# First layer and router of a four-layer block kernel ordered by halves of the batches

## The diff under test

The lists of all engines are put in another order. The first layer's attention is computed for batches 0 and 1 first; their residual, layer norm and router come before the output projection of batches 2 and 3. The steps run half by half: shared and gated steps of the first half, then shared and gated steps of the second. The layer norm, router and choice of the second half stand inside the loop of the first half. GpSimd's pieces 2 and 3 of the low weights stand inside its loop, behind step 1; ScalarE's copies for them stand ahead of its loop. The key blocks of the second layer are made by VectorE in the loop and no longer by GpSimd. Some PSUM banks are placed anew.

```diff
-        POS1 = OPEN1 + 9
-        SIM1 = 24
+        LN1, LOGITS1, CHOOSE1 = [6, 8], 11, 12
+        POS1 = 20
+        SIM1 = 30
+        KBLK1 = STEPS1 + 3
...
 # GpSimd
             rsqrt(0)
-            for k in range(4):
-                low_weights(k)
-            rsqrt(1)
-
-            for b in range(B):
+            low_weights(0)
+            rsqrt(1, [0, 1])
+            low_states(0)
+            low_states(1)
+            low_weights(1)
             for i in range(2 * STEPS1):
                 pool.wait_ge(sig["h_hi"], i + 1)
                 if i >= 3:
                     pool.wait_ge(sig["hg_used"], i - 2)
-                mid = H1 if i < OPEN1 else Hg
+                mid = H1 if shared1(i) else Hg
                 tt(Hlo[i % 3], mid[:, i % 2, :], Hhi[i % 3].bitcast(F32), ALU.subtract).then_inc(sig["h_lo"], 1)
+                if i == SHARED1 - 1:
+                    low_weights(2)
+                    low_weights(3)
+                    rsqrt(1, [2, 3])
+                if i in LN1:
+                    low_states(2 + LN1.index(i))
...
 # TensorE
+            def attn0():
+                queries0(0)
+                queries0(1)
+                values_kv0()
+                queries0(2)
+                queries0(3)
+                queries0_transpose(0)
+                queries0_transpose(1)
+                keys_values24()
+                attend0(0)
+                attend0(1)
+                o_transpose(0, 0)
+                o_transpose(0, 1)
+                o_project(0, 0, w("wp0"), row0[:, 3, :])
+                o_project(0, 1, w("wp0"), row0[:, 3, :])
+                queries0_transpose(2)
+                queries0_transpose(3)
+                attend0(2)
+                attend0(3)
+                ln_T(1, 0)
+                ln_T(1, 1)
+                router1(0)
+                o_transpose(0, 2)
+                o_transpose(0, 3)
+                o_project(0, 2, w("wp0"), row0[:, 3, :])
+                o_project(0, 3, w("wp0"), row0[:, 3, :])
...
-                        hf, m = step1(i)
+                        hf, m = divmod(i, STEPS1)
...
+                        if i == SHARED1:
+                            pe.wait_ge(sig["spread_set"], len(CUT1) - 1)
                         if m == SHARED1:
                             pe.wait_ge(sig["gT_set"], hf + 1)
+                        if i in LN1:
+                            ln_T(1, 2 + LN1.index(i))
+                        if i == LOGITS1:
+                            router1(1)
...
-                    if i == OPEN1 - 1:
+                    if i == SHARED1 - 1:
                         positions1(0)
                         gates_transpose(0)
...
 # ScalarE, ahead of and in its loop over the steps
+            exp_router1(0)
...
+            o_out(0, 2)
+            o_out(0, 3)
+            for k in range(4):
+                spread(k)
+            for k in (2, 3):
+                high_weights(k, 0)
+                high_weights(k, 1)
             for i in range(2 * STEPS1 + 1):
                 if i < 2 * STEPS1:
                     act.wait_ge(sig["mA"], i + 1)
...
                     A(H1[:, i % 2, :], PS[:, 6 + i % 2, :], ACT.Gelu_apprx_tanh).then_inc(sig["h1"], 1)
                 if i >= 1:
...
                     copy(Hhi[(i - 1) % 3], mid[:, (i - 1) % 2, :]).then_inc(sig["h_hi"], 1)
+                if i in LN1:
+                    ln_out(1, 2 + LN1.index(i))
+                if i == LOGITS1:
+                    exp_router1(1)
...
 # VectorE
             for part in range(5):
                 choose(0, part)
-            for part in range(3):
+            for part in range(2):
                 weigh(0, part)
+            residual(0, 2)
+            residual(0, 3)
+            weigh(0, 2)
             gates_out(0)
             experts1()
...
 # VectorE, experts1
+                    if i in (2, 3):
+                        ln_norm(1, i)
+                    if 0 <= i - CHOOSE1 < 5:
+                        choose(1, i - CHOOSE1)
+                    if 5 <= i - CHOOSE1 < 7:
+                        weigh(1, i - CHOOSE1 - 5)
+                    if i >= KBLK1 and (i - KBLK1) % 2 == 0 and i < KBLK1 + 2 * B:
+                        key_block2((i - KBLK1) // 2)
```

More of the change, by code:

```diff
@@ L121, in flamingo_blocks @@
         red2 = sb("red2", [P, 2, 2 * H])
+        qmax = sb("q_max", [P, 2, 2 * H])
         kT = sb("kT", [P, 2, B * KEYS])
@@ L243, in flamingo_blocks @@
         SHARED1 = SH0 // P
-        OPEN1 = 2 * SHARED1
-        HALF1 = SHARED1 + STEPS1
+        HALF1 = STEPS1
         ATT = [0, 2, 4]
-        KV0 = [3, 4, 5, 7]
+        KV0 = [0, 1, 4, 5]
         CUT1 = [0, 9, 18, 27, STEPS1]
@@ L291, in due, with shared1, gated1 @@
             return b if rest == 0 and 0 <= b < B else None
[L293 to L302, removed]
+        def shared1(i):
+            return i % STEPS1 < SHARED1
+        def gated1(i):
+            hf, m = divmod(i, STEPS1)
+            return hf * (STEPS1 - SHARED1) + max(0, m + 1 - SHARED1)
         def turn_bank(s, b):
+            if s == 1 and b >= 2:
+                return 2 * b - 3
             return {0: 6, 0.5: 4, 1: 6}.get(s, 0) + b % 2
@@ L321, in obank @@
         def obank(s, b):
-            return {1: b // 2, 3: b, 5: b}.get(s, b % 2)
+            return {0: (0, 1, 1, 3)[b], 1: b // 2, 3: b, 5: b}.get(s, b % 2)
         def ubank(s, u):
@@ L429, in _ @@
             pool.wait_ge(sig["xe_used"], UNITS3)
-            key_blocks(4)
+            key_blocks4()
             cast_ints()
@@ L479, in ln_T @@
                     pe.wait_ge(sig["q0T_set"], B)
+                if s == 1 and b >= 2:
+                    pe.wait_ge(sig["resid"], b + 1)
                 for j in range(2):
@@ L523, in setup_kv0, with queries0, queries0_transpose, attend0 @@
                         .then_inc(sig["kv0_mm"], 1)
[L525 to L538, removed]
+            def queries0(b):
+                ln_T(0, b)
+                got_hT(0, b)
+                if b >= 2:
+                    pe.wait_ge(sig["q0_sub"], b - 1)
+                for j in range(2):
+                    o = bank(2 + b % 2)[:, j * C:(j + 1) * C]
+                    mm(o, ones[:], row0[:, 0, :], start=True, stop=False)
+                    m = mm(o, h(b, j), w("wq0"), start=False, stop=True)
+                m.then_inc(sig["q0_mm"], 1)
+            def queries0_transpose(b):
+                pe.wait_ge(sig["q0_soft"], b + 1)
+                if b >= 2:
+                    pe.wait_ge(sig["q0T_set"], b - 1)
+                for j in range(2):
+                    m = tr(bank(6 + b % 2)[:, j * P:(j + 1) * P], O[:, 2 * b + j, :], ident)
+                m.then_inc(sig["q0T_mm"], 1)
+            def attend0(b):
+                pe.wait_ge(sig["q0T_set"], b + 1)
+                pe.wait_ge(sig["kvb_set"], B)
+                if b >= 2:
+                    pe.wait_ge(sig["o_tok"], b - 1)
+                else:
+                    pe.wait_ge(sig["q0_sub"], B)
+                for j in range(2):
+                    m = mm(bank(2 + b % 2)[:, j * (C + H):(j + 1) * (C + H)],
+                           qT[:, (2 * b + j) * P:(2 * b + j + 1) * P], kvb[:, b, :], start=True, stop=True)
+                m.then_inc(sig["kvo_mm"], 1)
+            def keys_values24():
                 pe.wait_ge(load["attn"], 16)
+                pe.wait_ge(sig["kvb_set"], B)
                 for k, s in enumerate((2, 4)):
@@ L595, in o_project @@
                 if s == 0 and b >= 2:
-                    pe.wait_ge(sig["resid"], b - 1)
+                    pe.wait_ge(sig["resid"], 2)
                 for j in range(2):
-                    o = bank(b % 2)[:, j * C:(j + 1) * C]
+                    o = bank(obank(s, b))[:, j * C:(j + 1) * C]
                     if bias is not None:
@@ L603, in o_project, with router1 @@
                 m.then_inc(sig["out_ready"], 1)
[L605 to L614, removed]
+            def router1(hf):
+                for b in (2 * hf, 2 * hf + 1):
+                    got_hT(1, b)
+                    for j in range(2):
+                        i = 2 * (b % 2) + j
+                        m = mm(bank(hf)[:, i * E0:(i + 1) * E0], h(b, j), w("router0"), start=True, stop=True)
+                m.then_inc(sig["r1_mm"], 1)
             def positions1(hf):
@@ L693, in experts1 @@
                         three(bank(6 + i % 2), w1, m, hThi[:, t], hTlo[:, t], True, True).then_inc(sig["mA"], 1)
-                        if i >= OPEN1:
-                            if i >= OPEN1 + 2:
-                                pe.wait_ge(sig["hg"], i - OPEN1 - 1)
+                        if not shared1(i):
+                            if gated1(i) > 2:
+                                pe.wait_ge(sig["hg"], gated1(i - 2))
                             g = m - SHARED1
@@ L702, in experts1 @@
                         v = i - LAG1
-                        hf, m = step1(v)
+                        hf, m = divmod(v, STEPS1)
```

(180 more changed lines are left out.)

18 lines of the change are left out of this document (7 added, 11 removed).

## The computation

```python
# first layer, attention: 16 heads of 8, softmax over the 8 channels of a head
q = softmax(heads(x @ Wq.T + bq)); k = softmax(heads(y @ Wk.T + bk)); v = heads(y @ Wv.T + bv)
D_inv = 1 / sum(q * sum(k over tokens))
out = (q + (q @ (k.T @ v)) * D_inv) @ Wp.T + bp

# first layer, feed-forward: router over 64 experts, the best 6 of each token
logits = x @ router_weight.T
scores = sigmoid(logits)
top_idx = top_k(scores + expert_bias, 6);  probs = top_scores / sum(top_scores)
# a token counts in an expert if its position among that expert's tokens is under CAP
xs = the chosen tokens of each expert
hmid = gelu(xs @ w1)                      # hidden size 64 for each of 64 experts
out = sum over chosen experts of probs * (hmid @ w2)
shared = gelu(x @ sw1.T) @ sw2.T          # hidden size 256, for all tokens
```

## Where the time went without the edit

| what | before |
|---|---|
| median time | 541.29 us (541.24 to 541.32, 3 runs) |
| profiled execution, its own time | 546.06 us |
| its span in the profile | 544.3 us |
| mean granted TensorE clock | 0.887 |
| busy, share of the span | PE 85%, PEld 67%, DVE 60%, ACT 45%, POOL 44% |
| first op of the choice for the first half (DVE) | starts at 53.72 us |
| first GELU of the experts (ACT) | starts at 59.01 us |
| first gated step of the experts (PE) | starts at 68.08 us |
| last matmul of the experts' accumulators (PE) | starts at 184.25 us |

### Its profile

How to read it: one execution, slowest core, us unless ns; L and a number is a source line. 1 busy time by engine, 2 the same in 40 slices (tenths; PEclk the granted TensorE clock), 3 DMA queues, 4 the chain that set the end, 5 groups by cost and what they waited for, 6 DMA issues and landing times.

```text
span 544.3 us, 7002 instructions
## 1 busy us (share of the span) xinstructions
PE 463.2 (85%) x2368; PEld 366.5 (67%) x2368; DVE 326.2 (60%) x825; ACT 242.7 (45%) x507; POOL 240.7 (44%) x196
## 2 busy tenths in 40 slices
PE   2776699999999889843998966979998989789797
PEld 1666488888778467732786645957786579646596
DVE  5667766644754476766343847774774700589943
ACT  1454555667676457411335331024543358234441
POOL 2396756778778424121686574133430000234420
PEclk9578789999999989955899995978995899989989
DMA  8500000000000370000000000020000000000001
GB/s 354 209 1 0 0 2 1 2 0 2 0 2 0 131 335 1 0 2 0 0 2 1 1 1 0 1 107 1 1 0 2 0 1 1 0 1 0 2 0 40
DMA packets 2195, 16.39 MB, mean 30 GB/s; under 512 B 368, under 2 KB 1008, under 8 KB 1264
## 3 DMA queue, kind: packets, MB, share of 16 engines
q1 hardware_dynamic: 2160, 15.94, 7.3%
HBM read 15.42 MB, written 0.52 MB: 29 GB/s over the span
## 4 chain that ended last, share of the span: by engine, by line
PE 49%; DVE 19%; POOL 18%; issue 9%; ACT 3%; DMA 1%; POOLq 0%; DVEq 0%; ACTq 0%
POOL rounded_scores L408 10%; POOL rounded_probsT L408 5%; PE banks L728 5%; PE banks L765 4%; PE banks L735 3%; PE banks L866 3%; PE banks L867 3%; PE banks L868 3%; PE banks L915 3%; DVE ln_h L1415 2%; DVE smax L1636 2%; DVE ln_stats L1399 2%; PE banks L1009 2%; PE banks L1061 2%; PE banks L958 2%
## 5 line engine op out<-in xcount | busy, mean ns | idle before, releaser
L361 POOL TENSOR_TENSOR ln_rstd<-ln_var_eps,half_neg 128x2 f32<-128x2 f32 x32 | 22.6, 706 | 145.7 <-DVE ln_var_eps L1404 145.6
L1586 DVE TENSOR_TENSOR scores<-region,banks 128x512 f32<-128x512 f32 x64 | 43.8, 687 | 49.0 <-POOL rounded_scores L408 23.5
L408 POOL TENSOR_TENSOR rounded_scores<-scores,rounded_probsT 128x512 fp32r<-128x512 f32 x43 | 55.9, 1300 | 17.5 <-ACT rounded_probsT L1282 17.5
L1275 ACT ACTIVATE region<-banks 128x512 f32<-128x512 f32 x68 | 40.6, 598 | 39.5 <-PE banks L659 36.5
L1209 ACT ACTIVATE scores<-scores 128x512 f32<-128x512 f32 x48 | 30.3, 631 | 53.5 <-DVE scores L1637 30.5
L735 PEld LDWEIGHTS banks<-in_first,scores 128*128 128x128 f32 x192 | 25.3, 152 | 35.1 <-issue 17.7
L1282 ACT CAST rounded_probsT<-scores 128x512 fp32r<-128x512 f32 x64 | 39.2, 613 | 6.0 <-DVE scores L1586 6.0
L1433 DVE SCALAR_TENSOR_TENSOR in_first<-banks,tanh_gain,in_first 128x256 f32<-128x256 f32 x32 | 15.2, 475 | 41.6 <-PE banks L986 30.7
L735 PE MATMUL banks<-in_first,scores 128*128 128x128 f32 x192 | 32.1, 294 | 9.4 <-ACT scores L1209 5.5
L1303 ACT CAST rounded_probsT<-scores 128x512 fp32r<-128x512 f32 x32 | 19.8, 620 | 43.0 <-PE banks L868 26.1
L1738 DVE TENSOR_TENSOR scores<-banks,hT 128x512 f32<-128x512 f32 x32 | 21.7, 689 | 23.6 <-POOL rounded_scores L427 12.4
(11 more groups left out here) (291 smaller groups left out, 1245.0 us busy)
## 6 DMA issues: line engine op xcount, KB each, us to landing
in_moe0a<-p_moe0a SPq DMA_DIRECT2D x1, 2176.0 KB, 12.0
in_moe0b<-p_moe0b SPq DMA_DIRECT2D x1, 2176.0 KB, 16.7
w_high<-p_mixw SPq DMA_DIRECT2D x1, 2080.0 KB, 8.1
in_moe0a<-p_moe2a SPq DMA_DIRECT2D x1, 2048.0 KB, 12.6
in_moe0b<-p_moe2b SPq DMA_DIRECT2D x1, 2048.0 KB, 17.6
w_high<-p_gqa SPq DMA_DIRECT2D x1, 1408.0 KB, 5.6
in_first<-p_first SPq DMA_DIRECT2D x1, 1228.0 KB, 5.4
in_attn<-p_attn SPq DMA_DIRECT2D x1, 993.0 KB, 7.3
```

Of the source, the lines that this page charges most:

```text
L408: tt(Hlo[i % 3], mid[:, i % 2, :], Hhi[i % 3].bitcast(F32), ALU.subtract).then_inc(sig["h_lo"], 1)
L1275: A(H1[:, i % 2, :], PS[:, 6 + i % 2, :], ACT.Gelu_apprx_tanh).then_inc(sig["h1"], 1)
L1586: tt(Hg[:, i % 2, :], H1[:, i % 2, :], PS[:, 4 + i % 2, :], ALU.mult).then_inc(sig["hg"], 1)
```

## Measured

Run time went up by 2.2%.

The changed kernel took 553.18 us in the median (550.08 to 557.71, 4 runs), the kernel before beside it 541.31 us (541.24 to 542.24, 4 runs): 1.022 times as long, 95% interval 1.0177 to 1.0262, so 2.2% slower. The profiled execution took 553.21 us, with a span of 551.4 us.

The account below looks back on a forecast made before the run. Chains of waits were taken to bound the kernel up to 68 us, then a full TensorE. Terms of 5.8, 1.3, about 1.7 and 1.4 us made 10.2 us: 541.3 + 10.2 = 551.5 us, range 546.5 to 556.

Parts of the forecast that it names:

- The direction and the wait: Slower, chance 0.90; GpSimd's low weights (9.8 us) and roots (1.5 us) delay step 2's accumulation, TensorE dry near 70 us.
- The gates: First half's gates, ending at 68.0 us before, were put at about 62 us, 6 us earlier.
- the deficit behind the wait: At 78.5 us the kernel before would have done about 25 more matmuls of the loop, 5.8 us.
- the second half's transposes and logits: Moved into TensorE's full stretch, they were to add 1.3 us.
- TensorE's restart at the low clock: Restarting TensorE at the low clock was to cost about 1.7 us.
- the two table loads: Second router's Exp inside the loop of GELUs brings two loads of 1.28 us, 1.4 us counted as stall.
- The sum of 10.2 us: Total predicted slowdown, added to 541.3 us to give 551.5 us.
- The way to the other side: Steps 0 and 1 leave GpSimd early, low weights made during VectorE's choice, TensorE never dry: 539 us; chance of faster 0.07.

## Afterwards

### Why the prediction was right in its range and mis-sized inside

**The main cause** of the slower kernel is that GpSimd makes half of the low weights (9.4 us) behind its low part of step 1, which it can only make once the gates of the first half are there, and that TensorE then waits for what stands behind them. With these low weights left out the kernel took 542.6 us in the median, 1.0015 times the kernel before (95% interval 0.9974 to 1.0056), instead of 553.2 us and 1.022 times: without that work the loss is gone, and what else the change wins and costs comes out about even. In the kernel before, GpSimd made these pieces from 33.2 to 42.7 us, ahead of the choice, and then still stood idle for 0.84 us before its next piece of work.

**The direction and the wait were right.** The prediction said that the rounded rows of step 1 reach GpSimd only behind the GELU of step 2, that the low weights and two inverse roots follow, that VectorE waits for the roots too, and that TensorE runs dry at step 5. TensorE's last matmul before the wait begins at 63.29 us, the next one at 71.34 us behind a wait of 7.65 us. The low weights took 9.4 us, where 9.8 us were counted.

**The gates were mis-sized.** I put the end of the first half's gates at about 62 us; they came at 55.9 us, 12.1 us earlier than before and not 6 us. The choice of the experts, which leads to them, began at 43.23 us, before at 53.72 us: 10.5 us earlier. It also ran beside an idle GpSimd: its first three operations took 0.41, 1.75 and 0.42 us, where they took 1.57, 1.75 and 2.08 us before, beside GpSimd's key blocks, which the change had moved away; that is another 2.8 us. The rest of the way to the gates took 1.2 us longer.

**So the deficit behind the wait was mis-sized too.** I counted that the changed kernel would be 25 matmuls, 5.8 us, behind at the end of the wait, at 78.5 us. With the gates 6 us earlier than thought the wait ended at 71.3 us, and step 6 began at 73.74 us, before at 72.98 us: 0.8 us behind. The wait only ate the lead.

**What came after was counted too low.** The prediction had 4.4 us for it: 1.3 for the second half's transposes and logits, 1.7 for TensorE's restart at the low clock, 1.4 for the two table loads that the exponential of the second router brings. From step 6 to step 67 it was 8.8 us (114.9 against 106.1 us). The table loads cost about 2.5 us: with another function in place of the exponential, and so no load, the steps near them took that much less, the whole loop 2.7 us. The restart was no term beside the wait: most of it fell ahead of step 6, and with the low weights left out, and so no long wait, only 0.7 us were won behind step 6. Two terms were missing altogether. The key blocks on VectorE cost 3.2 us of steps 38 to 48: moved out of that stretch they left it at 18.8 instead of 21.9 us. And the two shared steps of the second half now stand in the full stretch; the intervals ahead of steps 39 and 40, just behind them, take 2.33 and 2.66 us in place of 1.62 us, 1.8 us more. ScalarE there waits 1.47 and 1.74 us for GpSimd, which reads a shared step's rows straight from the GELU's buffer. That these waits are the cause is read from the trace and was not tried.

The books, from the first gated step to step 67: 111.0 us before, 132.6 us after. Of the 21.7 us more, 9.9 are the low weights, 2.8 the two shared steps that no longer lie ahead of the gates (1.39 us each), 2.5 the table loads, 3.2 the key blocks and 1.8 the slow steps 39 and 40; 1.5 are left for transposes, logits and restarts, which were not tried one by one. Less the 12.1 us of earlier gates that is 9.6 us. The medians differ by 11.9 us. The 2.3 us between are not settled: behind step 67, six of the seven profiles take 359.8 to 366.2 us with nearly the same instructions, and the profiled execution of the kernel before was itself 4.8 us over its median.

**The sum of 10.2 us was near the measured 11.9 us by luck, because two errors cancel**: about 5 us too much at the wait and 4.4 us too little behind it.

**The way to the other side was half right.** I wrote that low weights made while VectorE still chooses would give 539 us. Made there, they took TensorE's wait away (step 6 followed step 5 after 1.85 us instead of 10.91), but the choice got 5.6 us longer and the loop only 4.6 us shorter (the kernel's time, 551.0 us, rests on a single run). With the key blocks on GpSimd as well the kernel took 549.8 us, still 1.5% over the kernel before. I had left out that many of VectorE's operations take several times as long beside a busy GpSimd: one of 128x256 took 2.18 us instead of 0.43 us, one of 128x4 took 1.47 us instead of 0.17 us.

The Trainium skill, page SBUF — State Buffer, section "Who interferes with whom", says that VectorE and GpSimd share one pair of ports to SBUF, taken as an exclusive lock for a whole instruction, and that VectorE's instructions with at most one SBUF input, outside its two-port modes (which a copy can enter), stay clear of it. The traces agree: beside the key blocks on GpSimd a copy from SBUF went from 0.29 to 1.62 us, and the operation just ahead of it, which takes one of its inputs from PSUM, stayed at 0.41 us. Which mode the copy ran in, no run here shows.

### What to carry to other kernels

When a change lets a chain end earlier, look at every in-order list for work that was free in the old idle time and now stands behind the chain's end. Here 9.4 us of GpSimd's low weights ate a lead of 12.1 us, and put ahead of the loop, beside VectorE's choice, they drew that out by 5.6 us. So count idle time of GpSimd and of VectorE as one budget and not as two, until a trace shows that the operations in question run side by side at full speed: four key blocks put in a gap of 11 us of VectorE gained nothing, as they stretched the GpSimd work that made the gap by 3.9 us.

### What the runs showed of the hardware that I had not expected

- A tiny operation can be as dear as a large one beside a busy GpSimd. Four writes of 128x32 by VectorE took 0.69 us with GpSimd idle (timeline of the kernel before) and 5.87 us beside two low weights of 2.6 us (timeline of the changed kernel), on the chain that leads to the choice. The exponential that the choice needs was there at 38.28 us (last row), and the choice began at 43.23 us, so these four writes seem to have held it up by some 4.9 us; putting them elsewhere was not tried:

```profile
16.97 0.69 DVE L1480 TENSOR_SCALAR v<-ones,in_attn 128x32 f32<-128x32 f32 x4
```

```profile
37.46 5.87 DVE L1530 TENSOR_SCALAR v<-ones,in_attn 128x32 f32<-128x32 f32 x4
...
37.89 0.39 ACT L1278 ACTIVATE scores_r<-banks 128x256 f32<-128x256 f32 x1 [0.75 <-PE banks L642]
```

- It goes both ways. A key block of 128x1024 on VectorE took 1.21 us nearly alone and 3.1 us beside the low weights (12.47 us for four); a low weight of 128x1152 took 2.6 us with VectorE idle and 3.63 us beside the key blocks.
- A switch of ScalarE's table cost hardly more than the load itself: the copy ahead of it ended at 85.13 + 0.61 = 85.74 us and the exponential began at 87.06 us, 1.32 us later. The Trainium skill, page ScalarE: Activation LUTs, section "What ACT_TABLE_LOAD costs", gives 1283 ns for the load, with which the row's 1.28 us agrees, and a drain of 1380 ns more for each switch, about 2.66 us in all. Here the measurement decides: the switch took 1.32 us, with no room for such a drain.
- After its wait of 7.65 us TensorE ran at the lower of its two clock levels (1.2 GHz), with a granted clock of 0.50 from 71.3 to 75.2 us: the gate matmul at 71.34 us took 0.79 us and most up to 74.74 us 0.63 us, as against 0.39 us in the full stretch, at a granted clock of 1.00.
